# First attention stage: projections ahead of the fills, maxima moved from tile to rows, P times V for two key tiles at a time

### What is the reference?

```python
def _L0_attn_ref(x, wq, bq, wk, bk, wv, bv, wo, bo):      # x: (2, 512, 256), 16 heads of 16; cut
    q, k, v = heads(x @ wq + bq), heads(x @ wk + bk), heads(x @ wv + bv)
    scores = jnp.einsum('bhqd,bhkd->bhqk', q, k) / jnp.sqrt(jnp.float32(hd))
    scores = scores + (bias + causal)[None]               # ALiBi slopes, causal
    attn = jax.nn.softmax(scores, axis=-1)
    out = jnp.einsum('bhqk,bhkd->bhqd', attn, v)
    return out.transpose(0, 2, 1, 3).reshape(B, S, D) @ wo + bo
x = _layernorm(x + _L0_attn_ref(x, ...))                   # stage 1: the change acts here alone
x = _layernorm(x + _L0_ffn_ref(x, ...))                    # mixture of 8 experts, top 1, and a shared one
x = _layernorm(x + _L1_attn_ref(x, ...))                   # gated linear attention
x = _layernorm(x + _L1_ffn_ref(x, ...))                    # 16-head attention and a mixture of 16 experts, top 6
```

### Which lines change?

Projections 4 to 7 are issued right after the first four and the first half of V; ScalarE's and VectorE's part of them is reordered to match. The maxima of a group go by two DMAs directly from the tile `MAX_HL` to the two rows of `QK_STACK`, not through memory: groups 0 and 1 are issued by ScalarE, the others by GpSimd. `QK_STACK` has the batch as its outer dimension, so that a row of a group is contiguous. `PT` has a buffer for each of the four key tiles, and `values` handles two key tiles in one call. ScalarE copies the sums (`copy_ot`) after the second exponential of the next group's first key tile instead of after the first, and they are turned back one unit later.

```diff
--- before.py
+++ after.py
@@ -158,15 +158,15 @@
         W_A = [cut(19456 + 512 * n, 512).rearrange("p (k n) -> p k n", k=KD) for n in range(4)]
         QK_PARTS = cut(0, 3 * B * QT * S // 2, BF16).rearrange("p (n x t) -> p n x t", n=B * QT, x=3)
         QK_REST = cut(6144, 2 * S).rearrange("p (i t) -> p i t", i=2)
-        QK_STACK = [cut(21504 + 8192 * n, 8192, BF16).rearrange("p (h t) -> p h t", h=H) for n in range(2)]
-        STACK_ROWS = [[t[s:ROWS:SLOTS7, :, :] for s in range(SLOTS7)] for t in QK_STACK]
+        QK_STACK = [cut(21504 + 8192 * n, 8192, BF16).rearrange("p (c h t) -> p c h t", c=B, h=H) for n in range(2)]
+        STACK_ROWS = [[t[s:ROWS:SLOTS7, :, :, :] for s in range(SLOTS7)] for t in QK_STACK]
         MAX_HL = cut(42496, 2 * P, BF16)[0:4 * QT, :].rearrange("p (i a n) -> p i a n", i=2, a=2)
         V32 = cut(15360, TT * H * 32).rearrange("p (t h d) -> p t h d", t=TT, h=H)
-        PT = cut(37888, 2 * 2048).rearrange("p (i c n) -> p i c n", i=2, c=4)
+        PT = [cut(at, 4 * P * (QT - j)).rearrange("p (c n) -> p c n", c=4)
+              for j, at in enumerate((37888, 39936, 19456, 20480))]
         OT = cut(41984, 512)
         negmax0 = sb("negmax0", [P, B, H * QT])
         rinv0 = sb("rinv0", [P, QT * 4])
-        max_rows = nc.dram_tensor("max_rows", (GROUPS, 2, 4 * QT, P), BF16, kind="Internal").ap()
         masktb = sb("masktb", [P, P], BF16)
         AO = R
         scratch = nc.dram_tensor("qk_parts", (2, 3, D, T), BF16, kind="Internal").ap()
@@ -273,7 +273,7 @@
 
         SLOT_PARTS = [[0, 0, 1, 1, 0, 2], [0, 1, 0, 1, 2, 0]]
         BIAS_SLOT = 6
-        MAX_ROWS = slice(SLOTS7 * 4 + BIAS_SLOT, ROWS, SLOTS7 * 8)
+        MAX_ROWS = [SLOTS7 * d + BIAS_SLOT for d in (4, 12)]
         STACKED = [(0, 0, 4), (0, 4, 4), (1, 0, 8), (2, 0, 8), (3, 0, 8)]
         STACK_OF = [0, 1, 2, 2, 3, 3, 4, 4]
         PROJ = [(c, j, w) for c in range(B) for j in range(2) for w in range(2)]
@@ -306,14 +306,14 @@
             for n in range(STEP_FILLS[G][j]):
                 if at_fill < GROUPS * N_FILLS:
                     at_fill = ring_fill()
-            if j == 0 and G > 0:
+            if j == 1 and G > 0:
                 RING.append(("out", G - 1))
         RING.append(("out", GROUPS - 1))
 
 
         TAKES = []
         for r, use in enumerate(RING):
-            late = use[0] == "maxima" and RING[r + 1][0] == "fill"
+            late = use[0] == "maxima" and RING[r + 1][0] == "fill" and use[1] > 0
             if not late:
                 TAKES.append(use)
             if r and RING[r - 1] not in TAKES:
@@ -328,9 +328,21 @@
 
             quarter, first, heads = STACKED[n]
             c, h = quarter // 2, quarter % 2 * 8 + first
-            return (STACK_ROWS[w][s][:, h:h + heads, c * S:(c + 1) * S],
+            return (STACK_ROWS[w][s][:, c, h:h + heads, :],
                     scratch[w, SLOT_PARTS[w][s], HD0 * h:HD0 * (h + heads), c * S:(c + 1) * S]
                     .rearrange("(h d) t -> d h t", d=HD0))
+
+        def moved(k):
+
+            return (f"max_rows_first{k}", 32) if k < 2 else (f"max_rows_in{k % 2}", 32 * (k // 2))
+
+        def move_maxima(eng, k):
+
+            b, g = k // 4, k % 4
+            eng.wait_ge(sem("a_taken"), TAKEN["maxima", k])
+            for a, row in enumerate(MAX_ROWS):
+                eng.dma_start(QK_STACK[0][row:row + 1, b, 4 * g:4 * g + 4, :].rearrange("p h t -> p (h t)"),
+                              MAX_HL[:, k % 2, a, :]).then_inc(sem(moved(k)[0]), 16)
 
         def heads_of(k):
 
@@ -1764,17 +1776,11 @@
                 for s in range(BIAS_SLOT):
                     sp.dma_start(*stack_slot(n, 0, s)).then_inc(sem(f"stacked_q{n % 2}"), 16)
 
-            def store_maxima(k):
-                sp.wait_ge(sem("a_taken"), TAKEN["maxima", k])
-                wait(sp, sem(f"maxima_stored{k % 2}"), 16 * (k // 2))
-                sp.dma_start(max_rows[k].rearrange("a q n -> q a n"), MAX_HL[:, k % 2, :, :])\
-                    .then_inc(sem(f"maxima_stored{k % 2}"), 16)
-
             def load_experts(slots):
                 for slot_n in slots:
                     gu, dn = W_B(slot_n)
                     if slot_n == 5:
-                        sp.wait_ge(sem("a_values"), 32)
+                        sp.wait_ge(sem("a_values"), 2 * GROUPS)
                     if slot_n == 6:
                         sp.wait_ge(sem("a_proj"), TT)
                     src_gu = io["L0_shared_gate_up"] if slot_n == 0 else io["L0_w_gate_up"][slot_n - 1]
@@ -1790,23 +1796,18 @@
             store_parts(2)
             store_parts(3)
             stack_q(2)
-            store_maxima(0)
-            for n in (4, 5):
+            for n in range(4, 8):
                 store_parts(n)
             stack_q(3)
-            for n in (6, 7):
-                store_parts(n)
             stack_q(4)
             sp.dma_start(W_A[3], io["L0_attn_wo"].rearrange("(k p) n -> p k n", p=P)).then_inc(sem("w_o0"), 16)
             sp.dma_start(X[:, :, :], io["x"].rearrange("(t p) n -> p t n", p=P)).then_inc(sem("x_in"), 16)
             sp.dma_start(biasrow[:, 1, :], io["L0_attn_bo"].rearrange("(o n) -> o n", o=1).to_broadcast([P, D]))                .then_inc(sem("x_in"), 16)
-            store_maxima(1)
-            store_maxima(2)
             for w in range(2):
                 sp.wait_ge(sem(f"parts_stored{w}"), 64)
             for k in range(3, GROUPS):
+                sp.wait_ge(sem("a_taken"), TAKEN["maxima", k])
                 load_experts((k - 3,))
-                store_maxima(k)
             sp.dma_start(rw0[:, :, :], io["router_w0"].rearrange("(k p) e -> p k e", p=P)).then_inc(sem("route_in"), 16)
             sp.dma_start(rc[:, :], io["route_consts"]).then_inc(sem("route_in"), 16)
             load_experts(range(5, E0 + 1))
@@ -1820,7 +1821,7 @@
 
             def load_bias_rows(c):
                 for w in range(2):
-                    pool.dma_start(STACK_ROWS[w][BIAS_SLOT][:, :, c * S:(c + 1) * S], io["a_bias"][w])\
+                    pool.dma_start(STACK_ROWS[w][BIAS_SLOT][:, c, :, :], io["a_bias"][w])\
                         .then_inc(sem(f"bias_rows_in{c}"), 16)
 
             def stack_k(n):
@@ -1829,13 +1830,6 @@
                 wait(pool, sem(f"stacked_k{n % 2}"), 96 * (n // 2))
                 for s in range(BIAS_SLOT):
                     pool.dma_start(*stack_slot(n, 1, s)).then_inc(sem(f"stacked_k{n % 2}"), 16)
-
-            def load_maxima(k):
-                b, g = k // 4, k % 4
-                pool.wait_ge(sem(f"maxima_stored{k % 2}"), 16 * (k // 2 + 1))
-                pool.dma_start(QK_STACK[0][MAX_ROWS, 4 * g:4 * g + 4, b * S:(b + 1) * S],
-                               max_rows[k].rearrange("a (h i) n -> a h (i n)", i=QT))\
-                    .then_inc(sem(f"max_rows_in{k % 2}"), 16)
 
             load_bias_rows(0)
             nc.gpsimd.memset(V32[:, :, :, :], 0.0).then_inc(sem("v_padded"), 1)
@@ -1845,16 +1839,13 @@
             stack_k(1)
             stack_k(2)
             load_bias_rows(1)
-            load_maxima(0)
             stack_k(3)
             stack_k(4)
-            load_maxima(1)
-            load_maxima(2)
             pool.wait_ge(sem("x_in"), 32)
             nc.gpsimd.tensor_tensor(X[:, :, :], X[:, :, :], biasrow[:, 1, :].unsqueeze(1).to_broadcast([P, TT, D]),
                                     ALU.add).then_inc(sem("x_plus_bo"), 1)
-            for k in range(3, GROUPS):
-                load_maxima(k)
+            for k in range(2, GROUPS):
+                move_maxima(pool, k)
             nc.gpsimd.memset(zeros[:, :], 0.0).then_inc(sem("zeros_set"), 1)
             pool.wait_ge(sem("zeros_set"), 1)
             pool.dma_start(xs_rows[:, :].rearrange("(j p) n -> p j n", p=P),
@@ -1922,7 +1913,7 @@
 
             def stacked(w, b, h, lo, hi):
 
-                return QK_STACK[w][0:ROWS, h, b * S + lo:b * S + hi]
+                return QK_STACK[w][0:ROWS, b, h, lo:hi]
 
             def fill(k):
 
@@ -1962,7 +1953,7 @@
 
                 b, g, n = G // 4, G % 4, 2 * (4 * G + j) + x
                 if j == 0 and x == 0:
-                    pe.wait_ge(sem(f"max_rows_in{G % 2}"), 16 * (G // 2 + 1))
+                    pe.wait_ge(sem(moved(G)[0]), moved(G)[1])
                 wait(pe, sem("a_exp"), n - 1)
                 w = (QT - j) * P
                 for c in (2 * x, 2 * x + 1):
@@ -1972,18 +1963,18 @@
                     ins = nc.tensor.matmul(PS[:, c, 0:P], identb[:, :], masktb[:, :], start=False, stop=True)
                 ins.then_inc(sem("a_scores_t"), 1)
 
-            def values(G, j):
-
-                b, g, u = G // 4, G % 4, 4 * G + j
-                if u == 0:
+            def values(G, half):
+
+                b, g = G // 4, G % 4
+                if G == 0 and half == 0:
                     pe.wait_ge(sem("v_copied"), 4)
-                pe.wait_ge(sem("a_exp"), 2 * u + 2)
-                if j == 0:
+                pe.wait_ge(sem("a_exp"), 8 * G + 4 * half + 4)
```

(82 more changed lines are left out.)

### What did one profiled run look like?

One profiled execution on the slowest core, in us unless ns is written; L12 is line 12 of the kernel. 1 busy time (PEld: TensorE's weight loads), 2 busy tenths in 40 slices (PEclk: granted clock), 3 DMA queues, 4 the chain that ended last, 5 costly groups with the idle time before them and its releaser, 6 DMA issues. The chain is left out here.

```text
span 1075.3 us, 15651 instructions
## 1 busy us (share of the span) xinstructions
PE 978.5 (91%) x5461; PEld 713.8 (66%) x5462; DVE 621.8 (58%) x1314; ACT 406.7 (38%) x850; POOL 318.7 (30%) x395
## 2 busy tenths in 40 slices
PE   7879889999949998789999999999998799999994
PEld 3434455665623454568888888888887578888883
DVE  3656444222243457777777777877776665454445
ACT  2335642211205322255555555455555232222222
POOL 4420002000050555323343343343421224334320
PEclk8989999999969999999999999999999899999998
DMA  7744453011132000011112111112010214433311
GB/s 216 228 142 155 154 188 108 10 35 49 32 122 79 1 1 18 14 40 40 41 40 79 40 40 41 40 40 71 19 41 1 59 57 137 127 113 104 118 58 40
DMA packets 40962, 78.95 MB, mean 73 GB/s; under 512 B 5944, under 2 KB 25544, under 8 KB 40888
## 3 DMA queue, kind: packets, MB, share of 16 engines
q1 hardware_dynamic: 36120, 68.05, 19.6%
q0 software_dynamic: 3088, 8.33, 2.5%
q10 hardware_dynamic: 1680, 1.61, 0.5%
HBM read 68.66 MB, written 9.31 MB: 73 GB/s over the span
## 5 line engine op out<-in xcount | busy, mean ns | idle before, releaser
L1628 POOL CAST WP_high<-A 128x256 fp32r<-128x256 f32 x128 | 52.9, 413 | 238.2 <-DVE rinv L1414 231.8
L1314 ACT ACTIVATE A<-PS,negmax 128x128 f32<-128x128 f32 (+3 forms) x128 | 67.6, 528 | 130.1 <-DVE negmax L1408 130.1
L1630 POOL TENSOR_TENSOR WP_low<-A,WP_high 128x256 fp32r<-128x256 f32 x128 | 98.7, 771 | 10.2
L1519 ACT ACTIVATE A<-PS 128x512 f32<-128x512 f32 x50 | 29.8, 598 | 143.3 <-PE PS L1559 143.2
L1701 DVE TENSOR_TENSOR A<-PS,A 128x512 f32<-128x512 f32 x44 | 30.4, 691 | 84.6 <-PE PS L1559 80.9
L1559 PE MATMUL PS<-XT_high,W_high 128*128 128x512 f32 x200 | 78.3, 392 | 0.5 <-DVE XT_low L1261 0.5
L1559 PE MATMUL PS<-XT_high,W_low 128*128 128x512 f32 x200 | 78.0, 390 | 0.0
L1559 PE MATMUL PS<-XT_low,W_high 128*128 128x512 f32 x200 | 77.8, 389 | 0.0
L1417 DVE TENSOR_SCALAR A<-A,rinv 128x128 f32<-128x128 f32 (+3 forms) x128 | 74.8, 584 | 4.5
L2143 DVE TENSOR_REDUCE negmax<-PS 128x1 f32<-128x384 f32 (+3 forms) x88 | 53.5, 638 | 34.5 <-PE PS L1943 34.4
L1652 POOL CAST W_high<-A 128x768 fp32r<-128x768 f32 x25 | 29.7, 1188 | 139.0 <-PE PS L1571 126.4
(11 more groups left out here) (282 smaller groups left out, 2615.2 us busy)
## 6 DMA issues: line engine op xcount, KB each, us to landing
A<-in_w_qkv SPq DMA_DIRECT2D x16, 768.0 KB, 4.5
A<-in_w_chunks SPq DMA_DIRECT2D x25, 384.0 KB, 3.3
A<-in_L_w_gate_up SPq DMA_DIRECT2D x8, 1024.0 KB, 5.2
A<-in_L_w_down SPq DMA_DIRECT2D x8, 512.0 KB, 6.1
A<-in_w_o SPq DMA_DIRECT2D x16, 256.0 KB, 2.7
A<-cw_rows SPq DMA_DIRECT2D x8, 512.0 KB, 3.9
qk_parts<-A SPq DMA_DIRECT2D x8, 384.0 KB, 3.1
A<-qk_parts SPq DMA_DIRECT2D x18, 128.0 KB, 3.5
```

The source lines that it names most:

```text
L1314: nc.scalar.activation(PB1[:, N % 4, 0:w], PS[:, N % 2, 0:w], ACT.Exp, bias=negmax[:, N % 8:N % 8 + 1], accum_out=rowsum[:, N % 8:N % 8 + ...
L1628: nc.gpsimd.tensor_copy(WP[m % 2][0][:, half], raw).then_inc(sem("d_w_high"), 1)
L1630: nc.gpsimd.tensor_tensor(WP[m % 2][1][:, half], raw, WP[m % 2][0][:, half].bitcast(F32), ALU.subtract)\
```

### What were the times without the change?

| what | value |
|---|---|
| time, median of 3 runs | 1076.49 us (1075.85 to 1077.66) |
| profiled execution: its time | 1077.06 us |
| profiled execution: its span | 1075.3 us |
| TensorE busy | 978.5 us (91%) |
| VectorE busy | 621.8 us (58%) |
| ScalarE busy | 406.7 us (38%) |
| GpSimd busy | 318.7 us (30%) |
| first fill matmul starts at | 22.11 us |
| projections 4 to 7 on TensorE | 1.9 us each |
| first `scores_t` matmul starts at | 44.73 us |
| output projection of the first stage starts at | 144.31 us |

### Faster or slower?

Run time went down by 1.0%.

| | before | after |
|---|---|---|
| median of 4 runs | 1076.62 us (1075.85 to 1077.66) | 1065.69 us (1061.91 to 1068.37) |
| profiled execution: time, span | 1077.06, 1075.3 us | 1066.04, 1064.2 us |

The ratio of the times is 0.9895, with a 95% interval of 0.9864 to 0.9927: the kernel became faster by about 1%, 10.9 us between the medians.

What follows compares the result with a forecast made beforehand. The prediction took the first stage to be bound by TensorE, held up by waits. Savings of 4 + 5.5 + 2 + 5, about 16.5 us, gave 1060.0 us, range 1053 to 1068.

Steps and rivals of the forecast that it cites:

- three early terms: Up to the third group: projections first 4 us, maxima in one hop 5.5 us, less work at half clock 2 us.
- steady groups: Seven groups: sums copied later and P times V issued half as often save 0.7 us each, 5 us.
- Projections first: First wait: four projections moved there from between the fills start first scores near 40.5 instead of 44.7, about 4 us.
- Maxima in one hop: Second group's 7.2 us wait: moving maxima tile to rows directly saves 5 to 6 us, leaving 1 to 2.
- Clock: First stage: fewer stalls leave less work at the half clock, saving about 2 us.
- The way to be slower: Direct moves land late behind expert loads, eight groups wait 2.5 us each, early gains halved: about 1085 us; slower 0.04.

### Why was the prediction right, and where its gain was too large?

I forecast 1060.0 us with a range of 1053 to 1068, and the kernel takes 1065.69. The direction and the three early terms hold: up to the start of the third group they were to give 11.5 us together and gave 10.11. The forecast gain of 16.5 us came out as 10.9, because the steady groups gave far less than forecast. That the time is still inside the range is owed to the range's width: one of the four executions, at 1068.37, is outside.

**The main cause.** Stage one ends 11.69 us earlier, and 10.77 of this is gained before the second group starts: TensorE's first scores start 5.34 us earlier, and its wait for the second group's maxima fell from 7.2 to 3.1 us. Three parts of the change each bring 3.7 to 5 us, as taking each back alone shows: with the projections back between the fills the stage ends 3.66 us later, with the maxima through memory 4.96 us later, and with the copy of the sums early again 4.43 us later. The fourth part costs: with P times V for one key tile at a time the stage ends 6.03 us earlier than with the pair, of which 2.77 lie in the groups from the third on and 2.78 between the starts of the second and the third, where the clock fell in one execution and not in the other. The median was 3.7 us lower. These figures do not simply add up, since the wait for the second group's maxima swallows what comes before it, and the clock fell behind the holes in some of these kernels and stayed full in others.

**Projections first (forecast 4 us).** Right in mechanism, a little larger: the first transposed scores started at 39.39 us instead of 44.73. TensorE no longer stood idle 4.5 us for the stacked rows, nor 3.1 us before the first scores. I had put the work of the four projections at 7.2 us, where four times 1.9 would be 7.6; in their new place they took 6.87 (17.59 to 24.46). The fills started at 24.46, where I had said 24.8, and were then held for 2.7 us by VectorE, which still had parts of these projections to do between the maxima. The direct move has a share in this start: with the maxima through memory it comes at 41.68.

**Maxima in one hop (forecast 5 to 6 us off a wait of 7.2).** The wait fell by 4.1, to 3.1 us. I had assumed that the load of x would mostly have passed. It had not: x was issued at 47.38, the moves at 47.48, and the moves took 6.7 us to land, with the DMA engines fully busy. With x held back the wait was still 2.1 us, while the stacked q and k rows filled the engines. The third group's move, made while the engines rested, landed in 1.6 us. The Trainium skill's "DMA: Bandwidth & Descriptors", in "Queues, rings and completion order", says that each DMA engine takes the queues that have work in turn, a packet at a time. The trace agrees: the moves had a queue of their own and overtook x, which took 10.3 us to land, but they did not travel at the 1.6 us of the move that met no traffic.

**Clock (forecast 2 us).** About this size, by an estimate from the windows in which the granted clock (third number from the end) was down; the first three are of the kernel before, the other two of the changed one. TensorE's busy time is the one behind the comma:

```profile
22.00:27.00 5.00, 4.89 (x23) 2.33 (x23) 3.84 (x8) 0.00 (x0) 0.86 (x2) 0.55 0.76 252
47.00:51.00 4.00, 4.00 (x22) 1.33 (x20) 1.25 (x2) 1.93 (x3) 0.54 (x2) 0.58 0.46 156
65.00:71.00 6.00, 5.43 (x30) 2.79 (x31) 1.53 (x3) 1.48 (x3) 0.00 (x0) 0.51 0.00 1
...
29.00:34.00 5.00, 4.60 (x20) 1.98 (x21) 5.00 (x10) 0.20 (x1) 2.59 (x6) 0.66 0.99 290
54.00:61.00 7.00, 6.20 (x39) 3.17 (x40) 1.53 (x3) 2.25 (x4) 2.23 (x1) 0.53 0.54 165
```

TensorE's busy time times what is missing of the clock gives 6.5 us before (2.2, 1.7 and 2.7) and 4.5 after (1.6 and 2.9). How much of this reaches the end of the stage is open, as VectorE was busy for all of 29 to 34 us too. The stretch at half clock among the first group's scores is gone (0.58 in 47 to 51 us before, 1.00 there after). But behind the wait of 3.1 us the granted clock was still 0.50, until about 60.6 us, and the distance from the second group's start to the third's grew from 13.58 to 14.24 us.

**Steady groups (forecast 5 us): the step that failed.** I said that the late copy and P times V issued half as often would together give 0.7 us for each of seven groups, and that the larger blocks "should not starve" the other engines for long. From the third group to the output projection only 1.58 us came. The late copy is worth more than I gave it: 1.00 to 1.04 us a group, and 5.08 us over that stretch. The pair takes 2.77 us of it back (63.58 us with it, 60.81 without), and what else was changed costs another 0.73 (65.89 us with one key tile at a time and the copy early, 65.16 before the change). The timelines place this in VectorE's later normalisation, which delays the transposition of the maxima by 0.2 us a group. 5.08 less 2.77 less 0.73 is the 1.58 seen. In a full group the pair leaves VectorE without a fill for 1.33 us, and TensorE then waits 0.50 us for VectorE before the maxima are transposed. A wait for ScalarE of 0.87 us was traded for one for VectorE of 0.50. In the last group, which has no fills, TensorE also waits 0.5 us before P times V until the exponentials of both tiles are done, a wait that it does not have with one key tile at a time: the last group and what follows it, up to the output projection, take 13.60 us with the pair, 12.33 without, 12.80 before the change. VectorE's share of 6.84 us in 10 before the change looked like slack; its order of work had none at that place.

**The way to be slower.** A late direct move in every group did not come about. In full groups the moves landed in 4.8 to 5.0 us beside the load of an expert's weights, and TensorE never waits for one; only for the last group's it waited, 0.7 us.

### What carries over to other kernels?

On an engine that works in order, look at what stands between two pieces of work that another engine needs: an item that must wait (here the copy of the sums, 1.00 us) delays everything ready behind it, and moving it one place was worth 4.43 us alone. Grouping work into larger blocks gained nothing here, and it cuts off the supply of whoever feeds on the work between the blocks; count the ring of buffers against the length of the block, not the average share of busy time. When parts of a change pull in different directions, take each back alone: three good parts hid one that cost 2.77 us or more.

### What did the runs show of the hardware that I had not expected?

A DMA of 4 KB within the on-chip memory took 6.7 us from issue to landing with the DMA engines full (share 1.08 in 48 to 50 us), 3.8 us some 13 us earlier (share 1.19 in 34 to 36 and 0.39 in 36 to 38), and 1.6 us at 63.25 with the engines at rest (share 0.01).

The length of a wait alone did not tell whether the granted clock fell from the full 2.4 GHz to 1.2. At nearly the same place a wait of at most 2.6 us left it at 1.00 (the kernel with one key tile at a time; before the wait TensorE was busy 1.49 us in 48 to 50 and 1.69 in 50 to 52), while a wait of 2.1 us was followed by a fall to 0.52 (the kernel with x held back; 1.89 and 1.52). This luck is worth one to three us, by an estimate: the distance from the second group's start to the third's is 11.46 us in the first and 13.17 in the second, of which about 0.3 us is the pair itself in a full group. It may also be part of why the changed kernel's runs spread over 6.5 us, with mean clocks of 0.968 (1068.37 us) to 0.974 (1061.91 us); that was not tested.
